# Running sums of a four-tap convolution moved from SBUF to PSUM in a two-layer kernel

### What is the reference?

```python
xz = jnp.einsum('blc,dc->bld', x_flat, W_in)
x_branch, z_branch = jnp.split(xz, 2, axis=-1)
u = conv_general_dilated(x_branch..., conv_w, padding=[(D_CONV - 1, 0)], feature_group_count=D_INNER)  # 4 taps
u = silu(u + conv_b)
y = (y1 + y2 + y3 + y4) * silu(z_branch)
out = jnp.einsum('bld,cd->blc', y, W_out)
```

### What was edited?

The sum of group m is now written to, and read back from, the upper half of the PSUM bank from which ScalarE has read the gate's branch. ScalarE's silu reads it there and writes `u` in SBUF. So that a bank isn't written before its sum has been read, TensorE waits for the silu (`s_us`) where it waited for the copies out of the bank (`s_xb`), and ScalarE works in pairs of groups: branches 0 and 1, silu 0 and 1, then branches 2 and 3, silu 2 and 3. The wait for the projection of the chunk before (`s_ops`) moves from VectorE's first tap to ScalarE's silu.

```diff
--- before.py
+++ after.py
@@ -559,6 +559,11 @@
 
             return PHASES * b + w, PHASES * (b - 1) + w
 
+
+        def tap_sum(m):
+
+            return pxz[1 - m % 2][:, 256:256 + CHUNK]
+
         def bank_of(g, q, c):
 
             k = 3 * (PT * g + q) + c
@@ -770,12 +775,14 @@
                     if g == 0:
                         offsets(n + 1)
                     if before:
-                        for m in range(MT):
-                            branches(c, m)
-                        for m in range(MT):
-                            act.wait_ge(s_u, START + MT * c + m + 1)
-                            act.activation(u[:, m, :], u[:, m, :], ACT.Silu, bias=held.cb[:, m:m + 1]
-                                           ).then_inc(s_us, 1)
+                        for first_m in range(0, MT, 2):
+                            for m in (first_m, first_m + 1):
+                                branches(c, m)
+                            for m in (first_m, first_m + 1):
+                                act.wait_ge(s_u, START + MT * c + m + 1)
+                                act.wait_ge(s_ops, START + c)
+                                act.activation(u[:, m, :], tap_sum(m), ACT.Silu, bias=held.cb[:, m:m + 1]
+                                               ).then_inc(s_us, 1)
                     if not first:
                         next_halo(1 - g, SUMS * b + w)
 
@@ -857,7 +864,7 @@
                 pe.wait_ge(s_xna, START + a + 1)
                 pe.wait_ge(s_ych, START + a)
                 if before:
-                    pe.wait_ge(s_xb, START + MT * c)
+                    pe.wait_ge(s_us, START + MT * c)
                 for m in range(CT):
                     for k in range(CT):
                         mm = pe.matmul(pxz[0][:, m * 256:m * 256 + CHUNK], held.wi[:, k, m * P:(m + 1) * P],
@@ -876,7 +883,7 @@
 
                 if m == 0:
                     pe.wait_ge(s_xn, START + c + 1)
-                pe.wait_ge(s_xb, START + MT * c + max(0, m - 1))
+                pe.wait_ge(s_us, START + MT * c + max(0, m - 1))
                 if m == 1 and after:
                     pe.wait_ge(s_ych, START + a + 1)
                 for part in range(2):
@@ -1053,14 +1060,13 @@
                         src = xb[:, m, j:j + CHUNK]
                         if j == HALO:
                             dve.wait_ge(s_xb, START + MT * c + m + 1)
-                            dve.wait_ge(s_ops, START + c)
-                            dve.tensor_scalar(u[:, m, :], src, held.cw[:, m, j:j + 1], None, ALU.mult
+                            dve.tensor_scalar(tap_sum(m), src, held.cw[:, m, j:j + 1], None, ALU.mult
                                               ).then_inc(s_tap, 1)
                         else:
                             before_it = HALO * ms[0] + 2 * (HALO - 1 - j) + m % 2 + 1
                             dve.wait_ge(s_tap, START + HALO * MT * c + before_it)
-                            dve.scalar_tensor_tensor(out=u[:, m, :], in0=src, scalar=held.cw[:, m, j:j + 1],
-                                                     in1=u[:, m, :], op0=ALU.mult, op1=ALU.add
+                            dve.scalar_tensor_tensor(out=tap_sum(m), in0=src, scalar=held.cw[:, m, j:j + 1],
+                                                     in1=tap_sum(m), op0=ALU.mult, op1=ALU.add
                                                      ).then_inc(s_tap if j else s_u, 1)
 
             def gate(c):
```

### What did one profiled run look like?

How to read it: one execution, slowest core, us unless ns; L and a number is a source line. 1 busy time by engine, 2 the same in 40 slices (tenths; PEclk the granted TensorE clock), 3 DMA queues, 4 the chain that set the end, 5 groups by cost and what they waited for, 6 DMA issues and landing times. The chain is left out here.

```text
span 13780.6 us, 156838 instructions
## 1 busy us (share of the span) xinstructions
PE 10208.1 (74%) x53463; PEld 6089.9 (44%) x53463; DVE 9813.7 (71%) x8958; ACT 2412.4 (18%) x5247; POOL 9880.6 (72%) x10420
## 2 busy tenths in 40 slices
PE   5666666666777777777777787777777777777689
PEld 3333333333444444444444444444444444444447
DVE  4666666666777777777677777777777777777765
ACT  1111111111111111111111111211111111111124
POOL 3777777777777777777777777777777777777740
PEclk8787888888888888888888888888888888888889
DMA  6444444444444444444444444444433333333321
GB/s 198 134 131 133 135 133 133 131 133 131 126 131 132 131 134 131 133 131 133 123 134 131 133 134 131 132 131 133 131 117 119 121 119 121 120 122 119 121 81 43
DMA packets 1089533, 1753.51 MB, mean 127 GB/s; under 512 B 498608, under 2 KB 727344, under 8 KB 1088304
## 3 DMA queue, kind: packets, MB, share of 16 engines
q0 software_dynamic: 503040, 1378.50, 32.5%
q1 hardware_dynamic: 510768, 307.91, 7.9%
q10 hardware_dynamic: 75648, 66.08, 1.4%
HBM read 1561.68 MB, written 190.02 MB: 127 GB/s over the span
## 5 line engine op out<-in xcount | busy, mean ns | idle before, releaser
L683 POOL DMA_INDIRECT b_corners<-table,b_idx x10368 | 9845.5, 950 | 3259.3 <-issue 3222.2
L1019 DVE TENSOR_REDUCE b_samp<-b_corners 128x1152 f32<-128x4608 f32 x576 | 4657.0, 8085 | 667.9 <-PE b_ptr L834 613.2
L850 PE MATMUL b_pcv<-b_st,held_wf 128*64 128x380 f32 (+1 forms) x28416 | 4507.4, 478 | 0.0
L1014 DVE TENSOR_TENSOR b_corners<-b_corners,b_pwt 128x4608 f32<-128x4608 f32 x576 | 2852.1, 4952 | 1319.8 <-DMA b_corners<-table,b_idx 1254.5
L834 PE MATMUL b_ptr<-held_ident,b_samp 128*128 128x128 f32 x5184 | 1151.2, 373 | 3406.6 <-DVE b_samp L1019 3338.3
L850 PEld LDWEIGHTS b_pcv<-b_st,held_wf 128*64 128x64 f32 x28416 | 2006.1, 137 | 2477.1 <-issue 2476.5
L834 PEld LDWEIGHTS b_ptr<-held_ident,b_samp 128*128 128x128 f32 x5184 | 782.6, 186 | 3813.2 <-issue 2016.4
L702 ACT ACTIVATE b_st<-b_ptr 128x384 f32<-128x384 f32 x1728 | 820.9, 489 | 8260.9 <-PE b_ptr L834 8210.8
L844 PE MATMUL b_pcv<-b_st,held_wf 128*128 128x380 f32 (+2 forms) x3552 | 1207.7, 496 | 33.0 <-DVE b_x L1028 15.6
L1057 DVE TENSOR_SCALAR b_u<-b_xb,held_cw 128x192 f32<-128x192 f32 x576 | 190.2, 330 | 1177.2 <-ACT b_sz L723 1172.5
L844 PEld LDWEIGHTS b_pcv<-b_st,held_wf 128*128 128x128 f32 x3552 | 688.5, 198 | 469.6 <-issue 61.9
(11 more groups left out here) (119 smaller groups left out, 5065.7 us busy)
## 6 DMA issues: line engine op xcount, KB each, us to landing
b_corners<-table,b_idx POOLq DMA_INDIRECT x10368
b_ywin<-y_t SPq DMA_DIRECT2D x97, 576.0 KB
table<-b_yp SPq DMA_DIRECT2D x576, 96.0 KB
b_xres<-x_t SPq DMA_DIRECT2D x192, 192.0 KB
x_t<-b_x SPq DMA_DIRECT2D x192, 192.0 KB, 2.0
b_xa<-x_t SPq DMA_DIRECT2D x144, 192.0 KB, 4.2
y_t<-b_ych ACTq DMA_DIRECT2D x144, 192.0 KB, 2.3
b_xr<-x_t SPq DMA_DIRECT2D x144, 192.0 KB, 2.8
```

Of the source, the lines that this page charges most:

```text
L683: pool.indirect_dma_start(out=corners[q][:, t, :], out_offset=None, in_=rows, in_offset=bass.IndirectOffsetOnAxis(ap=idx[g][:, q, t:t + 1] ...
L850: mm = pe.matmul(dst[h * CG:(h + 1) * CG, :, cols], held.wf[:, g, 4 * h + j, 3 * dy + dx, :], src, start=False, stop=a == len(order) - 1 a ...
L1014: dve.tensor_tensor(v, v, bc(wt[g][:, q, :, :, :].rearrange("p t x y -> p (t x y)").unsqueeze(2), [P, 4 * SLOTS, CG]), ALU.mult).then_inc( ...
L1019: dve.tensor_reduce(samp[:], corners[q][:].rearrange("p t (k c) -> p t c k", k=4), AXIS.X, ALU.add).then_inc(s_samp[g][q], 1)
```

### What were the times without the change?

| what | value |
|---|---|
| time, median of 3 | 13787.64 us (13787.46 to 13787.67) |
| profiled execution | 13782.27 us, span 13780.6 us |
| GpSimd (POOL) busy | 9880.6 us (72%), 10420 instructions |
| VectorE (DVE) busy | 9813.7 us (71%) |
| TensorE (PE) busy | 10208.1 us (74%), granted clock 0.855 |
| ScalarE (ACT) busy | 2412.4 us (18%) |
| L683, gathers | x10368, 9845.5 us busy, mean 950 ns, idle before them 3259.3 us |
| L1057, first tap | x576, 190.2 us busy, mean 330 ns |
| L1062, the other taps | x1728, 592.6 us busy, mean 410 ns |

### What was predicted before the run?

The prediction took GpSimd's issue of gathers to bound the kernel: 13787.6 us, less 17 for faster gathers, plus 4 behind the last gather, gave about 13775 us, with a range of 13748 to 13794.

### What happened to the run time?

The kernel now needs 2.1% more time.

| what | before | after |
|---|---|---|
| time, median | 13787.55 us (13785.01 to 13787.67) | 14069.75 us (14067.91 to 14078.78) |
| ratio | | 1.0206, 95% interval 1.0193 to 1.022 |
| profiled execution, span | 13782.27 us, 13780.6 us | 14068.45 us, 14066.8 us |
| PE / DVE / POOL busy | 10208.1 / 9813.7 / 9880.6 us | 10577.8 / 9856.7 / 9854.0 us |

The kernel is slower by 282 us. The prediction said 13775 us, in a range of 13748 to 13794, so it missed.

A forecast was written before the change was run, and what follows sets the result against it.

The forecast's parts named there:

- the size of the shift: VectorE's next mixing and TensorE's convolution come later by 4 us a phase, 1 to 2 us more if PSUM sums are slower.
- 18 us to spare: First corner buffer: VectorE leaves it nearly 18 us before GpSimd may refill it, so the delay costs nothing in a phase.
- GpSimd's issue of gathers sets the pace: Where the change acts, 54 gathers take about 67.5 us a phase, and VectorE and TensorE wait inside it.
- Only behind the last gather does the shift reach the end: At the kernel's end, behind the last gather, the later side chain adds some 4 us.
- The gathers themselves get faster by 17 us: On GpSimd, sums in PSUM free its SBUF path and regain a third to a half of 43 us, taken as 17.
- The way to a slower time: Delay exceeds 18 us by 1 us every second phase, 72 us in all, about 13860 us; slower by over 0.2%: chance 0.06.

### Why was the prediction wrong?

The main cause of the slower time: the change makes TensorE wait some 3 us for ScalarE's silu in the middle of each chunk (3.17 us in one phase of a pair, 2.85 us in the other). Behind that wait its granted clock is low, 0.50 and 0.62, and 16 matmuls that take 2.8 us at 2.4 GHz take 5.49 and 4.55 us. The chain of VectorE, ScalarE and TensorE, which has to free the corner buffers, grows by 13.9 us in a pair of phases, over the 9.4 us that it could spare, and each pair lost the difference, 4.5 us (140.1 us instead of 135.6). With ten idle transposes, 1.26 us of work, put in front of the wait, the chain grew by 7.8 us only and the changed kernel took 13771.25 us, 0.9988 of the kernel before; without them it took 1.0206. So the new order and its waits alone cost no time; the low clock that comes with them does.

Two steps of the prediction failed, and the loss needed both: the size of the shift, which left out the matmuls' clock behind the new wait, and the claim that each phase has 18 us to spare and nothing builds up.

Point by point:

- *GpSimd's issue of gathers sets the pace before the change.* Right: 1.2555 us from gather to gather in the second image, with 0.9 us of waits for VectorE in the whole run.
- *The shift is 4 us a phase, 5 to 6 if sums in PSUM are slower.* Mis-sized. It was 6.5 us in one phase and 5.0 us in the other. The sums in PSUM added 0.1 us to a first tap (421 ns against 330) and nothing measurable to the kernel's time: with the new order but the sums in SBUF the kernel took 1.0198 of the time before, and with half of the sums in PSUM but the old order 0.9989. What was left out is that matmuls behind a new wait can have other durations than those in the profile before. With the clock held up the shift was 3.3 and 3.5 us in the two phases read, near the 4 us that I had taken, and 8 us a pair would have fitted in 9.4.
- *The slack is nearly 18 us in each phase and the delay can't build up, because VectorE waits for the gathers again.* This step failed outright. The 18 us are how far VectorE runs ahead of the refill of a corner buffer. That is a store, which can be emptied once, and not what a phase can absorb again and again. What can be absorbed again and again is the idle time in the loop of VectorE and TensorE: VectorE's waits for gathers, 139.0 us in 2000 us, or 9.4 us for a pair of phases. I named such a wait of 0.9 us as proof that delay doesn't carry over, where the size of these waits was the answer. Idle work put on VectorE in the kernel before shows the limit: 3.1 us a phase cost 0.13% (0.03 to 0.22), 5.6 us a phase cost 1.13% (0.97 to 1.3), with 1.7 us lost in a pair, about what 11.2 - 9.4 gives.
- *Only behind the last gather does the shift reach the end, with 4 us.* Wrong by the same step. The chain is behind at each image's end, and GpSimd's waits there grew by 19.4, 19.1 and 26.6 us, 65 us of the 286.
- *The gathers themselves get faster by 17 us.* Seen, though hidden by the loss, and mis-sized. They were busy for 9819.0 us with the sums in PSUM and for 9859.3 us with the same order and the sums in SBUF, 40 us more. With the clock held up, gathers start every 2000 / 1598 = 1.2516 us in the second image, against 1.2555 before. In the profiled executions the three images with taps were then 27 us shorter than before (8.7, 9.4 and 8.9 us), and GpSimd's waits at their ends 16 us longer (5.3, 3.7 and 6.6 us), where the prediction had 17 and 4. That its sum, 13775 us, comes near the 13771 us of the changed kernel with the clock held up is therefore luck in part.
- *The way to a slower time* had the right form, a shift over the slack by a little in each pair of phases, with too small a chance (0.06), as it was measured against 18 us.

Two sections of the Trainium skill bear on this. The page "TensorE: Matmul & The Clock Gate", section "HAM oscillation — how this bites in real kernels", tells of a matmul loop that waits for a DMA in each tile: the clock gate goes back to the half rate in each wait, the cost is paid once for each tile, and a loop that keeps TensorE busy avoids it. The traces here agree for a wait for ScalarE in each phase: 0.62 and 0.50 behind it, 1.00 in the two phases read with the transposes in it. They also show that it doesn't happen each time: in the last image the clock was 1.00 behind a wait of 2.84 us. By the page "SBUF — State Buffer", section "SBUF: two separate sides", VectorE and GpSimd share a pair of SBUF ports, which a VectorE operation in a two-port mode, or one with two SBUF inputs while GpSimd reads SBUF, takes for its whole length. A multiply-add whose running sum lies in PSUM has one SBUF input less. The 40 us of gather time between sums in SBUF and in PSUM agree with it, but no run here tells it from another hindrance in SBUF.

What stays open: why the same wait was followed by a low clock in the second and third image and by a full one in phases of the last; and why, with 5.6 us of delay a phase, a longer idle time of TensorE ahead of its transposes (11.78 us against 6.81) came with shorter matmuls behind them (6.18 us against 6.89 for 32).

### What carries over to other kernels?

A distance to a buffer's refill is a store that a delay in every turn empties; what a turn can absorb is the idle time that lies inside the loop, summed over its turns, and it should be set against the sum of the shifts. When a change puts a wait on TensorE, price the matmuls behind it at the lower of the granted clocks that the profile shows as well, and not only at the durations they had without the wait. Here idle matmuls in that wait were worth 2% of the whole kernel.

### What did the runs show of the hardware?

- With a wait of 2.85 to 3.17 us left idle on TensorE, the granted clock behind it was 0.62 and 0.50 in the phases read. Ten transposes of 128 columns, 1.26 us of TensorE's time in all, in front of a wait that still lasted 1.75 to 2.08 us, were enough for 1.00 behind it in the two phases read. Over the whole run, where not every phase recovered, the matmuls of the branches were busy for 919.2 us instead of 1216.3, against 890.6 before the change. In the last image a wait of 2.84 us left idle was followed by 1.00.
- More idle time on TensorE doesn't always mean a lower clock behind it: with 5.6 us of delay a phase, the idle time ahead of the transposes with g = 1 was 11.78 us instead of 6.81, and the 32 matmuls behind them took 6.18 us instead of 6.89.
- A first tap that writes PSUM took 421 ns against 330 into SBUF; the multiply-adds that read and write PSUM took 415 ns against 410.
